# Scores with the query token on the partition, q's norm applied behind them, x kept at both row halves, and the ffn's variance refined in PSUM

### What is the reference?

```python
def attn_layer(x, Wqkv, qs, ksc, Wo):          # HEADS 16, DIM_HEAD 64, WINDOW 32
    q, k, v = jnp.split(x @ Wqkv, 3, -1)       # then one row per head
    q, k = l2norm(q) * qs, l2norm(k) * ksc
    q = q * cos * scale + rotate_half(q) * sin * scale
    k = k * cos / scale + rotate_half(k) * sin / scale
    sim = q @ k_of_this_and_the_last_window.T * 8.0      # banded mask
    return softmax(sim) @ v_of_both_windows @ Wo

def ffn_layer(x, g, bln, W1, b1, W2, b2):
    xn = (x - mu) / jnp.sqrt(var + 1e-05) * g + bln
    a, gate = jnp.split(xn @ W1 + b1, 2, -1)
    return a * gelu(gate) @ W2 + b2

for i in range(6):
    x = attn_layer(shift_tokens(x), ...) + x
    x = ffn_layer(shift_tokens(x), ...) + x
```

### Which lines change?

Each score matmul is now one head and one window: 64 rows of q's tile (`QL`, no zeros) by 32 tokens, so that the token is on the partition and the two halves of the softmax are the heads of the two row halves. With the token on the partition, q's inverse norm is applied to the shifted scores (`scale_q`) and no longer to q. The turned x is kept once per 64 rows by ScalarE and copied to the other row half by two DMAs (`swap_x`). The ffn's epsilon is added inside ScalarE's `Ln` and the Newton steps work on the variance in PSUM. The order on GpSimd and ScalarE changes with it.

```diff
@@ sync: new
+        def swap_x(sp, g):
+            sp.wait_ge(s_xkept.sem, s_xkept.at(g))
+            for up in range(2):
+                sp.dma_start(XK[g % 2][rows(up), 2:4, :], XK[g % 2][rows(1 - up), 0:2, :])...
@@ GpSimd
-                def scale(g, c):
+                def scale_k(g, c):
...
+                def scale_q(g, e):
+                    pool.wait_ge(s_shift.sem, s_shift.at(g, e))
+                    pool.wait_ge(s_rnorm.sem, s_rnorm.at(2 * g + 1))
+                    v = by_head(PL[:, e, :])
+                    r = RN[g % 2][:, HEADS + e:2 * HEADS:2]...to_broadcast([P, 8, DH])
+                    pool.tensor_tensor(v, v, r, ALU.mult).then_inc(s_qscaled.sem, 1)
@@ GpSimd, order in a slot
                     if here(k - 1):
+                        scale_q(k - 1, 0)
+                        scale_q(k - 1, 1)
                         normalise(k - 1, 0)
...
                         inverse_norms(k, 0)
-                        scale(k, 0)
-                        scale(k, 1)
-                        clamp(k, 1)
-                        rotate(k, 2)
-                        inverse_norms(k, 1)
-                        scale(k, 2)
-                        rotate(k, 3)
-                        scale(k, 3)
+                        scale_k(k, 0)
+                        scale_k(k, 1)
+                        rotate(k, 2)
+                        clamp(k, 1)
+                        rotate(k, 3)
+                        inverse_norms(k, 1)
@@ TensorE
                 def turn_qk(g, c):
-                    pe.wait_ge(s_scaled.sem, s_scaled.at(g, c))
+                    if c < 2:
+                        pe.wait_ge(s_scaled.sem, s_scaled.at(g, c))
+                    else:
+                        pe.wait_ge(s_rot.sem, s_rot.at(g, c))
...
-                    for pr in range(4 * a, 4 * a + 4):
+                    for pr in range(PAIRS):
+                        if e == 0 and pr % 4 == 0:
+                            pe.wait_ge(s_qkept[pr // 4].sem, s_qkept[pr // 4].at(g))
                         for w in windows(t):
-                            o = SCORE[a][w % 2 * DH:w % 2 * DH + DH, (pr % 4) * P + w // 2 * DH:(pr % 4) * P + w // 2 * DH + DH]
+                            o = SCORE[e][w * WIN:(w + 1) * WIN, pr * DH:(pr + 1) * DH]
                             c0 = t * P + (w - 1) * WIN
-                            m = pe.matmul(o, QZ[:, pr, w, :], KL[l % 2][:, pr, c0:c0 + 2 * WIN], start=False, stop=pr % 4 == 3, skip_group_check=True)
+                            m = pe.matmul(o, QL[rows(e), pr, w * WIN:(w + 1) * WIN], KL[l % 2][rows(e), pr, c0:c0 + 2 * WIN], start=False, stop=pr == PAIRS - 1, tile_position=(e * DH, w * WIN), skip_group_check=True)
...
-                    pe.matmul(HEAD[i][:, :], XK[g % 2][r, 1 - wp, :], PT[r, :, wp * DH:(wp + 1) * DH], start=True, stop=True)...
+                    for w in (2 * wp, 2 * wp + 1):
+                        if w in windows(g % TILES):
+                            for r in range(2):
+                                m = pe.matmul(HEAD[2 * wp + r][:, w % 2 * 256:w % 2 * 256 + 256], XK[g % 2][rows(r), w % 2 + 2 * (wp != r), :], PT[rows(r), :, w * WIN:(w + 1) * WIN], start=True, stop=True)
...
@@ ScalarE
-                def keep_q(g, a):
+                def keep_q1(g):
+                    act.activation(QL[:, 4:8, :], QK_TURN[3][:, :]..., ACT.Copy)...
                 def exp(g, a):
-                    act.wait_ge(s_shift.sem, s_shift.at(g, a))
+                    act.wait_ge(s_qscaled.sem, s_qscaled.at(g, a))
...
-                    act.activation(RSF[:, c], VEF[:, c], ACT.Ln).then_inc(s_ffnguess.sem, 1)
+                    act.activation(RSF[:, c], MISC[:, part(g % TILES, VAR)], ACT.Ln, bias=EPS[:, 0:1]).then_inc(s_ffnguess.sem, 1)
@@ ScalarE, order in a slot
-                    for i in turns(k - 1)[:1]:
-                        keep_heads(k - 1, i)
+                    if here(k - 1):
+                        keep_heads(k - 1, 0)
                     if here(k - 2):
                         ffn_square(k - 2)
+                    if here(k - 1):
+                        keep_heads(k - 1, 1)
                     if here(k):
                         guess_norms(k, 1)
-                    for i in turns(k - 1)[1:-1]:
-                        keep_heads(k - 1, i)
+                    if here(k - 1):
+                        keep_heads(k - 1, 2)
                     if here(k - 2):
                         ffn_guess(k - 2)
...
@@ VectorE
-                def keep_q(g, a):
+                def keep_q0(g):
+                    dve.tensor_copy(QL[:, 0:4, :], QK_TURN[2][:, :]...)...
...
-                def ffn_eps(g):
...
+                    if step == 0:
+                        dve.scalar_tensor_tensor(v, v, LN_EPS, RSF[:, c], ALU.add, ALU.mult)...
+                    elif step == 1:
+                        dve.scalar_tensor_tensor(v, v, -0.5, RSF[:, c], ALU.mult, ALU.mult)...
+                    else:
+                        dve.scalar_tensor_tensor(RSF[:, c], v, 1.5, RSF[:, c], ALU.add, ALU.mult)...
...
-                def keep_x(g):
-                    dve.wait_ge(s_xturned.sem, s_xturned.at(g, 1))
-                    dve.tensor_copy(XK[g % 2][:, 1, :], UP[1][:, SPARE]).then_inc(s_xkept[1].sem, 1)
```

More of the change, by code:

```diff
@@ L92, in build @@
         B1 = sb('B1', [P, DEPTH, 2 * len(FFC)])
-        BAND = sb('BAND', [P, 2, P])
+        BAND = sb('BAND', [P, 2, 2 * WIN])
         PAST = sb('PAST', [P, 1])
-        bandb = sb('bandb', [P, 2, 4, P], BF16)
+        bandb = sb('bandb', [P, 2, PAIRS, 2 * WIN], BF16)
         SQF = sb('SQF', [E, P])
@@ L99, in build @@
         mhalf = sb('mhalf', [P, KEYS])
+        EPS = sb('EPS', [P, 1])
         s_const = sig('s_const')
@@ L120, in load_vo @@
             sp.dma_start(WO[:, :, :], wo[l].rearrange('(c p) e -> p c e', p=P)).then_inc(s_vo_in.sem, 16)
+        def swap_x(sp, g):
+            sp.wait_ge(s_xkept.sem, s_xkept.at(g))
+            for up in range(2):
+                sp.dma_start(XK[g % 2][rows(up), 2:4, :], XK[g % 2][rows(1 - up), 0:2, :]).then_inc(s_xswapped[g % 2].sem, 16)
         def newton(dve, guess, v, done, unit, step):
@@ L137, in build @@
         SS = sb('SS', [P, 2 * HEADS])
-        RN = sb('RN', [P, 2 * HEADS])
+        RN = [sb(f'RN{i}', [P, 2 * HEADS]) for i in range(2)]
         RW = sb('RW', [P, 2 * HEADS])
         KL0 = sb('KL0', [P, PAIRS, FRAME])
-        QZ = sb('QZ', [P, PAIRS, 4, 2 * WIN])
-        XK = [sb(f'XK{i}', [P, 2, E]) for i in range(2)]
+        QL = sb('QL', [P, PAIRS, P])
+        XK = [sb(f'XK{i}', [P, 4, E]) for i in range(2)]
         WU0 = sb('WU0', [E, HEADS, E])
@@ L232, in build @@
         s_rot = sig('s_rot', 4)
-        s_scaled = sig('s_scaled', 4)
+        s_scaled = sig('s_scaled', 2)
+        s_qscaled = sig('s_qscaled', 2)
         s_qkturned = sig('s_qkturned', 4)
         s_kkept = sig('s_kkept', 2)
-        s_qkept = [sig(f's_qkept{e}', 2) for e in range(2)]
+        s_qkept = [sig(f's_qkept{a}') for a in range(2)]
         s_scores = sig('s_scores', 2)
@@ L245, in build @@
         s_pkept = sig('s_pkept', 2)
-        s_xturned = sig('s_xturned', 2)
-        s_xkept = [sig(f's_xkept{back}') for back in range(2)]
+        s_xturned = sig('s_xturned')
+        s_xkept = sig('s_xkept')
+        s_xswapped = [sig(f's_xswapped{i}') for i in range(2)]
         s_heads = sig('s_heads', 4)
@@ L321, in windows, with head_of @@
             return range(skip(t) // WIN, P // WIN)
[L324 to L332, removed]
+        def head_of(j):
+            r, b = divmod(j, PAIRS)
+            return 4 * (b % 4) + 2 * r + b // 4
         def vo_bank(l, q):
@@ L377, in _ @@
                 for k in range(-1, TOTAL):
+                    if k >= 0:
+                        swap_x(sp, k)
                     l, t = divmod(k, TILES)
@@ L381, in _ @@
                         load_vo(sp, l + 2)
+                    l, t = divmod(k - 2, TILES)
                     if t == 2 and 2 <= l + 2 < DEPTH:
-                        sp.wait_ge(s_front.sem, s_front.at(k))
-                        sp.wait_ge(s_down.sem, s_down.at(k))
+                        sp.wait_ge(s_front.sem, s_front.at(k - 2))
+                        sp.wait_ge(s_down.sem, s_down.at(k - 2))
                         load_layer_weights(sp, l + 2)
@@ L452, in _ @@
                 pool.memset(mhalf[:, :], -0.5).then_inc(s_const.sem, 1)
-                pool.wait_ge(s_const.sem, 8)
+                pool.memset(EPS[:, :], LN_EPS).then_inc(s_const.sem, 1)
+                pool.wait_ge(s_const.sem, 9)
                 pool.wait_ge(d_veps.sem, 1)
@@ L458, in _ @@
                 for first in range(2):
-                    pool.tensor_copy(bandb[:, first, :, :], BAND[:, first:first + 1, :].to_broadcast([P, 4, P])).then_inc(s_const.sem, 1)
-                pool.memset(QZ[:, :, :, :], 0.0).then_inc(s_zero.sem, 1)
```

(119 more changed lines are left out.)

64 lines of the change are left out of this document (29 added, 35 removed).

### What did one profiled run look like?

One profiled execution on the slowest core, in us unless ns is written; L12 is line 12 of the kernel. 1 busy time (PEld: TensorE's weight loads), 2 busy tenths in 40 slices (PEclk: granted clock), 3 DMA queues, 4 the chain that ended last, 5 costly groups with the idle time before them and its releaser, 6 DMA issues.

```text
span 556.4 us, 11511 instructions; the slowest of 8 cores (551.5 to 556.4 us)
## 1 busy us (share of the span) xinstructions
PE 512.2 (92%) x4015; PEld 364.8 (66%) x4015; DVE 389.2 (70%) x880; ACT 316.5 (57%) x688; POOL 291.2 (52%) x438
## 2 busy tenths in 40 slices
PE   8699999999779999999999999999999999989886
PEld 5356765766557667667676676676766766767566
DVE  3344556658577788687787887887877878768734
ACT  2444655454444666657656666565575665655653
POOL 2421433225485574864846846657448566383510
PEclk9889999999898999999999999999999999899999
DMA  8940000020000200032001120030200300000000
GB/s 225 223 150 2 2 1 2 11 67 2 0 1 1 68 11 1 1 114 77 1 2 48 67 78 2 0 110 6 77 2 1 114 3 0 2 1 1 5 1 10
DMA packets 15291, 20.72 MB, mean 37 GB/s; under 512 B 1408, under 2 KB 11908, under 8 KB 14468
## 3 DMA queue, kind: packets, MB, share of 16 engines
q1 hardware_dynamic: 15236, 20.00, 12.0%
HBM read 19.82 MB, written 0.18 MB: 36 GB/s over the span
## 4 chain that ended last, share of the span: by engine, by line
PE 33%; POOL 27%; DVE 20%; issue 11%; ACT 3%; SPq 2%; DMA 1%; DVEq 0%; POOLq 0%
POOL T L416 10%; POOL T L409 10%; DVE NML L1120 4%; PE bank L566 4%; PE bank L673 4%; DVE RSL L1128 4%; DVE T L1097 4%; PE bank L651 3%; PE bank L758 3%; PE bank L718 3%; PE bank L575 3%; ACT PR L922 3%; PE bank L590 2%; DVE SS L1104 2%; DVE T L1096 2%
## 5 line engine op out<-in xcount | busy, mean ns | idle before, releaser
L409 POOL TENSOR_TENSOR T<-T 128x512 f32<-128x512 f32 x72 | 91.9, 1276 | 22.4 <-DVE T L1097 20.9
L440 POOL TENSOR_TENSOR PL<-PL,RIL 128x512 f32<-128x512 f32 x36 | 37.5, 1043 | 115.4 <-DVE RIL L1131 115.4
L416 POOL TENSOR_TENSOR T<-T,RN 128x512 f32<-128x512 f32 x72 | 74.9, 1052 | 6.5
L701 PEld LDWEIGHTS bank<-YS,WU 128*128 128x128 f32 x576 | 69.6, 192 | 7.7 <-issue 7.7
L701 PE MATMUL bank<-YS,WU 128*128 128x128 f32 (+1 forms) x576 | 72.2, 274 | 0.0
L651 PE MATMUL bank<-ident,T 128*128 128x128 f32 x288 | 45.7, 289 | 26.0 <-POOL T L416 18.7
L468 POOL TENSOR_SCALAR PR<-PR,RI 128x512 f32<-128x512 f32 x48 | 32.6, 692 | 66.5 <-DVE RI L1212 66.3
L631 PE MATMUL bank<-WQK,ZA 128*128 128x512 f32 x144 | 66.7, 605 | 0.0
L651 PEld LDWEIGHTS bank<-ident,T 128*128 128x128 f32 x288 | 31.3, 144 | 46.9 <-POOL T L416 25.2
L692 PE MATMUL bank<-PT,XK 64*128 64x512 f32 x132 | 59.6, 641 | 0.0
L922 ACT ACTIVATE PR<-PR,NM 128x512 f32<-128x512 f32 x48 | 34.3, 715 | 43.3 <-DVE NM L1237 43.3
(11 more groups left out here) (117 smaller groups left out, 962.9 us busy)
## 6 DMA issues: line engine op xcount, KB each, us to landing
WQK<-wqk_dram SPq DMA_DIRECT2D x6, 1024.0 KB, 6.7
WVT<-wvt_dram SPq DMA_DIRECT2D x6, 512.0 KB, 5.1
WO<-wo_dram SPq DMA_DIRECT2D x6, 512.0 KB, 6.5
W1S<-w_dram SPq DMA_DIRECT2D x6, 341.0 KB, 7.5
MASK<-mask_dram SPq DMA_DIRECT2D x3, 256.0 KB, 10.7
W2S<-w_dram SPq DMA_DIRECT2D x6, 114.0 KB
WR<-attn_Wr_dram SPq DMA_DIRECT2D x1, 512.0 KB, 11.8
W<-attn_Wk_dram SPq DMA_DIRECT2D x1, 384.0 KB, 5.9
```

Of the source, the lines that this page charges most:

```text
L409: pool.tensor_tensor(t1, t1, t2[:, :, ::-1, :], ALU.add).then_inc(s_rot.sem, 1)
L416: pool.tensor_tensor(t1, t1, r, ALU.mult).then_inc(s_scaled.sem, 1)
L701: m = pe.matmul(MISC[:, part(t, Y)], WU[l % 2][:, h, :], YS[:, h, part(t)], start=h == 0, stop=h == HEADS - 1)
```

### How long did it take before?

| | before |
|---|---|
| median of 3 runs | 560.81 us (559.27 to 561.61) |
| profiled execution: its time / span of the slowest core | 558.66 us / 556.4 us |
| PE busy | 512.2 us (92%) |
| DVE busy | 389.2 us (70%) |
| ACT busy | 316.5 us (57%) |
| POOL busy | 291.2 us (52%) |
| chain that ended last | PE 33%, POOL 27%, DVE 20%, issue 11%, ACT 3% |
| granted TensorE clock of the 8 cores | 0.978 to 0.991 |

### What did the forecast say?

The prediction took the chain from one slot's first score maximum to the next slot's scores, mostly on GpSimd, as the bound. About 1.2 us more per slot, 20 us over 17 slots, less 1 us in the prologue, gave 580 us (556 to 602).

### Did it help?

Slower: a run takes 8.6% more time than it did.

| | before | after |
|---|---|---|
| median | 560.04 us (4 runs) | 608.0 us (605.36 to 609.34, 4 runs) |
| ratio after / before | | 1.0858 (95% interval 1.0789 to 1.0927) |
| profiled execution: its time / span | 558.66 / 556.4 us | 609.11 / 607.3 us |
| PE busy | 512.2 us (92%) | 547.5 us (90%) |
| DVE busy | 389.2 us | 367.8 us |

What follows compares the result with a forecast made beforehand.

Steps and rivals of the forecast that it cites:

- the new wait on ScalarE: In each slot, ScalarE, running in order, waits for GpSimd's clamp of q's sums, expected about 2.4 us later than at 404.32.
- The clamp comes about 2.4 us later: GpSimd's clamp of q's sums: second rotation 0.9 to 1.4 us later, plus 1.28 us for the third quarter's rotation ahead.
- The second rotation: On GpSimd, put 0.9 to 1.4 us later, because VectorE waits for the first new product and has little slack behind.
- the new product of GpSimd between shift and exponential: A GpSimd product of 1.05 us between each shift and its exponential; VectorE waits for the first of them.
- The Gelu comes 1.3 to 1.9 us later: ScalarE's Gelu, begun at 409.73 before, comes 1.3 to 1.9 us later behind the clamp, partly taken up by slack.
- The narrow score matmuls: On TensorE, the first half of the scores, 1.09 us before, takes 0.5 us more with twice the matmuls per head set.
- The slot grows by 1.2 us: Each slot of about 21.7 us, between first maxima over the scores, grows by about 1.2 us; 20 us over 17 slots.
- The work ahead of the first slot is 1 us shorter: The prologue ahead of the slots saves 1 us.
- Together: 580 us, slower: Whole kernel: 20 us more over 17 slots, less 1 us in the prologue, gives 580 us; chance of slower 0.68.
- The strongest way to the other side: Gelu chain's slack takes the later clamp, narrow matmuls cost nothing, 1 us of GpSimd's per slot kept: 544 us; faster 0.24.

### Why the prediction missed

Forecast were 580 us (556 to 602), slower; measured were 608.0 us. The place of the new wait on ScalarE was right and the direction came out right, but the time was outside the range, and the largest part of the loss was not in the sum.

The main cause of the outcome: the clamp of q's sums on GpSimd was put behind one more rotation, ScalarE's fixed order has the guess of q's norm (which needs that clamp) ahead of two evictions of the heads out of PSUM, and TensorE needs those banks. TensorE so stood idle for 1.7 us on average in each slot, one pass of the loop (31.7 us in 19 waits, 2.8 us at the longest, against 7.2 us before). Behind such an idle stretch its granted clock went from 1.00 to 0.50 in most slots, in one case from 414 to 431 us. With six unused matmuls put into that wait, and all else of the change kept, the kernel took 565.0 us at a clock of 0.99 instead of 608.0 us at 0.90: 43 of the 48 us are the price of the clock.

Step by step, with times within a slot counted from its first maximum over the scores:

- *The step that failed is one that the sum did not have.* It priced ScalarE's wait for the clamp only along the chain to the Gelu (1.2 us a slot) and took every TensorE duration at the clock of before, 0.98. The same wait passes through the head evictions to TensorE, which had little to do there, and the clock that fell behind it was the largest term of all, 43 us.
- *The clamp comes about 2.4 us later and ScalarE waits for it.* Right in its mechanism, too large in its size: at full clock it came after 14.53 us instead of 12.80, 1.7 us later. The second rotation moved by 0.5 us where 0.9 to 1.4 was forecast; the new product of GpSimd between shift and exponential was nearly hidden.
- *The Gelu comes 1.3 to 1.9 us later.* At full clock, with the wait filled, it came after 19.11 us instead of 18.21, 0.9 us later.
- *The narrow score matmuls cost 0.5 us more for the first half of the scores.* They cost nothing: at full clock 64 instructions with 64 rows and 32 columns of weights took 1.10 us, where 32 with 128 rows and 64 columns had taken 1.15 us (so each has a quarter of the weights, not half as the prediction says). At half clock the same 64 took 1.93 us. The Trainium skill, "TensorEngine Tiling (Array Packing)", section "Key Properties", states that different tiles can load weights and multiply in parallel; twice the instructions in the same time agrees with that.
- *The slot grows by 1.2 us.* At full clock it grew by 0.64 us (22.80 against 22.15, with the wait filled), 11 us in 17 slots.
- *The work ahead of the first slot is 1 us shorter.* The first maximum came at 137.8 us instead of 147.3 on one core and at 139.2 instead of 143.8 on another, 4.5 to 9.4 us sooner. So 11 us of chain less some 5 to 9 there fit the 4.6 us by which the kernel with the filled wait is above the 560.4 us of before.
- *Together: 580 us, slower.* At full clock the change costs some 5 us and not 19, which is 0.8% and no clear loss. So the direction came out right by luck, through the clock, a cause that was not in the sum.
- *The strongest way to the other side: enough slack for the later clamp, 544 us.* The slack was not there, but the gain behind that sentence was: with the clamp moved back ahead of that rotation the kernel took 539.4 us, and with ScalarE's guess moved behind its evictions 535.3 us. The whole change with one of these two repairs is about 4% faster than before; one line of order turned that into 8.6% slower.
- That the order alone is enough was shown in the kernel before: with only GpSimd's order changed it took 609.0 to 617.5 us at a clock of 0.92.

What was not tried: how the 0.6 us that a slot gains without the late clamp divides among the product taken off GpSimd, the copy by DMA and the variance in PSUM. It also stays open why some waits of 1.8 to 2.2 us were not followed by the low clock.

### What carries over to other kernels?

When a change moves a small step on an engine that is not the bottleneck, follow it through the fixed orders of the engines behind it to TensorE, and ask how long TensorE then stands still. Look at the granted clock in that stretch before and behind the wait, since the slow stretch behind it can last several times as long as the wait (17 us behind 1.84 us here). Test it with unused matmuls in the wait; if the time falls although work was added, repair the order, here by letting nothing urgent stand behind the guess. A change that is 8.6% slower as a whole may hold a gain of 4% and one misplaced line, so look for the line before the change is dropped.

### What did the runs show of the hardware?

- A wait of 1.84 us on TensorE, behind two stretches of 2 us in which it was busy for 1.57 and 1.74 us, was followed by half the clock. The low clock then lasted 17 us in this case and about 3 us in another (from 445 to 448 us), with TensorE busy throughout. On another core of the same execution waits of 2.24 and 1.83 us were followed by no change of the clock. Where the longest such wait was 1.6 us, in the kernel with the clamp moved back, 15 of 17 slots kept their full clock.
- The eight instructions of the four projections took 5.20 us where they began at half clock (at 428.31 us, with full clock again from about 431) and 3.70 us at full clock (at 452.55 us). The first half of the scores at half clock in the kernel after, at full clock with the clamp moved back, and with the wider matmuls before:

```profile
424.04 1.93 PE L690 MATMUL bank<-KL,QL 64*32 64x64 f32 x64
```

```profile
422.00 1.10 PE L690 MATMUL bank<-KL,QL 64*32 64x64 f32 x64
```

```profile
390.32 1.15 PE L673 MATMUL bank<-KL,QZ 128*64 128x64 f32 x32
```

- The last Newton step of the ffn, which read two tiles in SBUF before, took 1.07 us on VectorE in every third slot, for work that otherwise takes 0.29 us. One of the slow ones started at 407.21 us, while GpSimd's product with the norms ran from 407.09 to 408.13, and ended at 408.28. The Trainium skill, "SBUF — State Buffer", section "🔬 SBUF: two separate sides", says that VectorE and GpSimd share one pair of ports as an exclusive lock, and that a VectorE operation with two SBUF inputs waits for a GpSimd operation that reads SBUF; these times agree. The two rows of that place before, and shortest, median and longest in ns of the step:

```profile
407.09 1.04 POOL L416 TENSOR_TENSOR T<-T,RN 128x512 f32<-128x512 f32 x1
407.21 1.07 DVE L131 SCALAR_TENSOR_TENSOR RSF<-VEF,RSF 128x128 f32<-128x128 f32 x1
```

```profile
L131 DVE SCALAR_TENSOR_TENSOR RSF<-VEF,RSF x21: 257/291/1073, 90.3 to 549.4; 128x128 f32<-128x128 f32 x15, 128x96 f32<-128x96 f32 x6
```

- With one input in PSUM the step was not held up. In the kernel after, it never met so long a GpSimd operation, so its longest time there, 0.292 us, shows nothing; in the kernel with the guess moved behind the evictions it started 0.12 us into one and took 0.29 us:

```profile
345.23 1.27 POOL L415 TENSOR_TENSOR T<-T 128x512 f32<-128x512 f32 x1
345.35 0.29 DVE L1166 SCALAR_TENSOR_TENSOR RSF<-bank,RSF 128x128 f32<-128x128 f32 x1
```

- The copies of x to the other row half, by two DMAs in each slot, landed 2.0 us after their issue (median) and are in no wait of TensorE's list.
